# Loading the first block's indices by themselves, and issuing the K chunks one by one behind the gathers

## The chip, the core and the metric

The kernel runs on one core of a Trainium2 chip. The metric is device time in microseconds (us), the median of several executions. Only one core is used, so there is no other core to wait for.

## What is computed

The kernel is the upper part of a recommendation model for a batch of 1024. For each sample, 32 embedding rows of 64 floats are looked up in 32 tables, one row per table. All 496 pairs of different features (i < j) are combined by a bilinear form with a 64x64 matrix of their own, and the results go through a small three-layer network:

```python
e = jnp.stack([tbl_0[ids[:, 0]], tbl_1[ids[:, 1]], ..., tbl_31[ids[:, 31]]], axis=1)   # 1024 x 32 x 64
z = jnp.sum(e, axis=-1)                                                                # 1024 x 32
outer = jnp.einsum('bpd,pde,bpe->bp', e[:, II, :], kernels, e[:, JJ, :])               # 1024 x 496
h = jnp.concatenate([z, outer, dense_ctx], axis=1)                                     # 1024 x 544
h = jnp.maximum(h @ W_top1 + b_top1, 0.0)
h = jnp.maximum(h @ W_top2 + b_top2, 0.0)
y = h @ W_top3
```

## The kernel before

**Blocks and pairs.** The batch is cut into 4 blocks of 256 samples (two chunks of 128). Within a block the 32 features are taken two at a time, as 16 "pairs of features", from the highest pair down. Pair n of the whole run (0 to 63) belongs to block n // 16. For each pair GpSimd (POOL) issues four indirect DMAs (line 285: two features by two chunks of samples). Each fetches 128 rows of 256 bytes, by a column of indices in `ids_all`, into one of 8 slots of `x_nat`. A pair is complete when its slot's semaphore `s_gather[slot]` has counted all four. POOL issues all 256 gathers in one loop; only the reuse of a slot makes it wait (line 280).

**The transpose.** TensorE (PE) waits for a complete pair (line 371), transposes it with two matmuls (line 378), and ScalarE (ACT) copies the result into `x2` (line 301).

**The units.** A unit is one matmul pair with two 64x128 slices of K, the bilinear matrices (lines 398 and 400); two units make a "super" s, of which a block has 64. VectorE (DVE) multiplies the outcome by the other feature (lines 348 and 352), and PE sums over the partitions with a selector matrix (line 416). A super can run only when the pairs that it needs have been transposed, and the first supers need few pairs: the work is triangular.

**K.** K is 8 MB and stays in SBUF as 16 chunks of 512 KB, each of 8 units, that is of four supers: chunk c serves supers 4c to 4c+3. In block 0 the first super of each chunk waits for that chunk's own semaphore (line 386). SyncE's queue (SP) issues all 16 chunk loads at the start, one after another and without any wait (lines 252 and 253), then the two biases and W_top3 (lines 254 to 256), then W_top1 with 1280 KB and W_top2 with 512 KB (lines 257 and 258). These weights are first used in the network at the end. The K loads and the weight loads share one queue.

**The indices.** All the indices, 128 KB, are one load on ACT's queue (line 292). POOL waits for it before the first gather (line 274).

**The order of the work on PE** is a list written out by a small planner (lines 178 to 208) before the program runs. It assumes that pair n can be taken at 8.0 + 5.1 (n+1) of its time units, a super costs 0.95 and a round of sums 1.0. PE follows this list strictly in order. Its beginning, with P for a pair's transposes, u for a super and s for a round of sums, is:

```
P0 P1 P2 u0 P3 u1 u2 u3 P4 u4 u5 P5 u6 u7 P6 u8 u9 u10 s0-s3 P7 u11 u12 u13 P8 u14 u15 u16 s4-s6
P9 u17-u20 P10 u21 u22 s7-s9 P11 u23-u27 P12 u28 s10-s12 P13 u29-u33 P14 u34 s13-s15 u35 P15 ... P22 u58 u59 u60
```

After block 3's supers come the last sums and the network's three layers, on PE with ACT and DVE for the evictions.

Of the kernel before, what the change touches and what calls it, by code (L numbers as in the profile page):

```python
# [6 lines left out]
F = 32  # L7
D = 64
NF = F // 2
# [7 lines left out]
CHUNKS = W // PART  # L17
# [75 lines left out]
def build(nc, ids, tables, kmat, dense_t, w1, b1, w2, b2, w3, out):  # L93
# [6 lines left out]
    X_SLOTS = 16 // CHUNKS  # L100
# [2 lines left out]
    N1, N2 = H1 // PART, H2 // PART  # L103
    OTHER_LEAD = 3
    SUM_LAG = 3
    SUM_BATCHES = [4, 3, 3, 3, 3]
    assert sum(SUM_BATCHES) == ROUNDS_A_Z

    with ExitStack() as ctx:
        def sb(name, shape, dt=fp32):  # L110
            return ctx.enter_context(nc.sbuf_tensor(name, shape, dt))

        def sem(name):
            return ctx.enter_context(nc.semaphore(name))
# [9 lines left out]
        ids_all = sb("ids_all", [PART, HALVES * BT * F], i32)  # L124
# [12 lines left out]
        z_ps = ctx.enter_context(nc.psum_tensor("z_ps", [PART, HB], fp32))  # L137
        xt_ps = ctx.enter_context(nc.psum_tensor("xt_ps", [PART, HB], fp32))

        s_ids = sem("ids_loaded")  # L140
        s_small = sem("small_loaded")
        s_w = sem("mlp_weights_loaded")
        s_k = [sem(f"k_loaded{c}") for c in range(K_CHUNKS)]
# [2 lines left out]
        s_gather = [sem(f"gathered{n}") for n in range(X_SLOTS)]  # L146
# [14 lines left out]
        GATHERED = 16 * 2 * CHUNKS  # L161
# [5 lines left out]
        def pair_m(n):  # L167
            return n // NF, NF - 1 - n % NF

        def x2_of(b):  # L170
            return x2[:, b % X_BLOCKS]

        def pairs_needed(s):
            return s // S * NF + NF - min(a for a, _ in SUPERS[s % S])
# [6 lines left out]
        while units < ALL_S:  # L181
# [7 lines left out]
            elif pairs_needed(units) <= pairs:  # L189
# [6 lines left out]
                now += UNIT  # L196
                if units - SUM_LAG >= A_ROUND * (rounds + SUM_BATCHES[batches % len(SUM_BATCHES)]):
                    for _ in range(SUM_BATCHES[batches % len(SUM_BATCHES)]):
                        plan.append(("sum", rounds))
# [22 lines left out]
        def z_done_half(h, gen):  # L222
            return max(z_done(b, gen) for b in range(h * SUB, h * SUB + SUB))

        def block_cols(b):
            return slice(b * W, b * W + W)

        def cols(h):
            return slice(h * HB, h * HB + HB)
# [6 lines left out]
        def bank(q):  # L236
            q = q % BANKS
            return (xt_ps[:, :], *(t_ps[:, n // 2, n % 2 * HB:n % 2 * HB + HB] for n in range(2 * T_SLOTS)), z_ps[:, :])[q]


        def by_act(q):
            return q % 2 == 0

        def evicted(q):

            return len([k for k in range(q + 1) if by_act(k)]), len([k for k in range(q + 1) if not by_act(k)])
# [2 lines left out]

        @block.sync  # L250
        def _(sp):
            for c in range(K_CHUNKS):
                sp.dma_start(k_sb[:, c * K_HALF:c * K_HALF + K_HALF], kmat[c]).then_inc(s_k[c], 16)
            sp.dma_start(b1_sb[:, :], b1).then_inc(s_small, 16)
            sp.dma_start(b2_sb[:, :], b2).then_inc(s_small, 16)
            sp.dma_start(w3_sb[:, :], w3).then_inc(s_small, 16)
            sp.dma_start(w1_sb[:, :, :], w1).then_inc(s_w, 16)
            sp.dma_start(w2_sb[:, :, :].rearrange("p (t k) n -> p t (k n)", t=2), w2).then_inc(s_w, 16)
            for h in range(HALVES):

                sp.wait_ge(s_zout, z_done_half(h, None))
                sp.dma_start(z_sb[DENSE_ROW:DENSE_ROW + DENSE, LAST_Z, cols(h)], dense_t[:, cols(h)])\
                    .then_inc(s_dense[h], 16)
            sp.wait_ge(s_hact, evicted(len(LAYERS) - 1)[0])
            sp.wait_ge(s_hdve, evicted(len(LAYERS) - 1)[1])
            sp.dma_start(out, y_sb[:, :]).then_inc(s_out, 16)
            sp.wait_ge(s_out, 16)

        @block.gpsimd
        def _(pool):  # L270
            pool.wait_ge(s_const, 1)
            nc.gpsimd.affine_select(out=ident[:, :], in_=ident[:, :], compare_op=ALU.not_equal, fill=1.0,
                                    base=0, pattern=[[-1, PART]], channel_multiplier=1).then_inc(s_ident, 1)
            pool.wait_ge(s_ids, 16)
            for n in range(PAIRS):
                b, m = pair_m(n)
                slot = n % X_SLOTS
                if n >= X_SLOTS:

                    pool.wait_ge(s_xt, n - X_SLOTS + 1)  # L280
                for r in range(2):
                    f = 2 * m + r
                    for c in range(CHUNKS):
                        at = (b * CHUNKS + c) * F + f
                        nc.gpsimd.indirect_dma_start(  # L285
                            x_nat[:, slot, c, D * r:D * r + D], None, tables[f],
                            bass.IndirectOffsetOnAxis(ap=ids_all[:, at:at + 1], axis=0),
                        ).then_inc(s_gather[slot], 16)

        @block.scalar  # L290
        def _(act):
            act.dma_start(ids_all[:, :], ids).then_inc(s_ids, 16)
            for what, n in plan:
                if what == "pair":
                    b, m = pair_m(n)
                    if b >= X_BLOCKS:

                        act.wait_ge(s_prod, (b - X_BLOCKS + 1) * S)
                        act.wait_ge(s_xsum, b - X_BLOCKS + 1)
                    act.wait_ge(s_xt, n + 1)  # L300
                    nc.scalar.copy(x2_of(b)[:, m, :], xt_ps[:, 0:W]).then_inc(s_x2, 1)  # L301
                elif what == "other":
                    b, k = n // S, ALL_INNER.index(n)
                    a = SUPERS[n % S][0][0]
                    act.wait_ge(s_x2, pairs_needed(n) - 1)
                    if k >= O_SLOTS:

                        act.wait_ge(s_t, ALL_INNER[k - O_SLOTS] + 1)
                    nc.scalar.copy(x_other[D:PART, k % O_SLOTS, :, :], x2_of(b)[0:D, a + 1:a + 2 * SUB:2, :])\  # L309
                        .then_inc(s_other, 1)  # L310
                elif what == "embedding sums":
                    act.wait_ge(s_xsum, n + 1)
                    nc.scalar.copy(z_sb[:, LAST_Z, block_cols(n)], xt_ps[:, 0:W]).then_inc(s_zout, 1)
                elif what == "sum" and n % ROUNDS_A_Z == ROUNDS_A_Z - 1:
                    b, gen = n // ROUNDS, n % ROUNDS // ROUNDS_A_Z
                    act.wait_ge(s_sum, n + 1)
                    nc.scalar.copy(z_sb[:, gen * SUB:gen * SUB + SUB, block_cols(b)],  # L317
                                   z_ps[:, :].rearrange("p (j b) -> p j b", b=W)).then_inc(s_zout, 1)
            act.wait_ge(s_small, 48)
            for q, (layer, h, n) in enumerate(LAYERS):  # L320
                if not by_act(q):
                    continue
                act.wait_ge(s_layer, q + 1)
                if layer == 3:
                    nc.scalar.copy(y_sb[0:1, cols(h)], bank(q)[0:1, :]).then_inc(s_hact, 1)
                else:
                    bias, dst = (b1_sb, h1_sb) if layer == 1 else (b2_sb, h2_sb)
                    nc.scalar.activation(dst[:, n, cols(h)], bank(q), RELU, bias=bias[:, n:n + 1]).then_inc(s_hact, 1)

        @block.vector  # L330
        def _(dve):
# [5 lines left out]
            for s in range(ALL_S):  # L337
                b, units = s // S, SUPERS[s % S]
                if s >= P_SLOTS:

                    dve.wait_ge(s_sum, (s - P_SLOTS) // A_ROUND + 1)
                dve.wait_ge(s_t, s + 1)
                dst = prod[:, s % P_SLOTS, :].rearrange("p (r j b) -> p r j b", r=2, b=W)
                src = t_ps[:, s % T_SLOTS, :].rearrange("p (r j b) -> p r j b", r=2, b=W)
                if units[0][1] is None:
                    a = units[0][0]
                    xj = x2_of(b)[:, a:a + 2 * SUB, :].rearrange("p (j r) b -> p r j b", r=2)
                    nc.vector.tensor_tensor(dst, src, xj, ALU.mult).then_inc(s_prod, 1)  # L348
                else:
                    for at, m, step, n in runs([m for _, m in units]):  # L350
                        xj = x2_of(b)[:, m:m + step * (n - 1) + 1:step, :].unsqueeze(1).broadcast_to([PART, 2, n, W])
                        last = nc.vector.tensor_tensor(dst[:, :, at:at + n, :], src[:, :, at:at + n, :], xj, ALU.mult)  # L352
                    last.then_inc(s_prod, 1)
# [186 lines left out]
```

## Time and profile before

| | us |
|---|---|
| runs of the kernel before (three) | 486.45, 486.73, 486.78 |
| median | 486.73 |
| the profiled execution, its own time | 486.58 |
| its span, first to last instruction | 484.8 |
| PE busy with matmuls | 451.1 (93% of the span) |
| DVE busy | 300.4 (62%) |
| POOL busy with issuing gathers | 242.8 (50%) |
| ACT busy | 45.2 (9%) |

How to read it: the span is 1.8 us shorter than the execution's own time, which also holds what lies before the first and after the last instruction. Times in rows are us from the span's start. PE is the matrix engine's matmul queue and PEld its weight loads, which overlap it. A bracket at the end of a row of the timeline, such as [0.75 <-DMA x_nat], is how long the engine was idle just before it and what ended that. A busy share says little here by itself, since stages differ: what counts is which wait ends last in each stage.

### The profile page before, as it was taken

The page shows a single profiled execution, that of the slowest core. Times are in us where ns is not written, and L with a number is a line of the kernel's source. Part 1 is how long each engine was busy: PE and PEld are TensorE (multiplying, and loading weights), DVE is VectorE, ACT ScalarE, POOL GpSimd, SP SyncE. Part 2 cuts the span into 40 slices and gives each one's busy share as a digit, 9 for nine tenths or more (in the row PEclk, how much of TensorE's full clock was granted, in tenths as well). Part 3 has the DMA queues.
Part 4 walks back from the last instruction along what each step waited for, and adds up shares of the span by engine and source line. Part 5 has one row for each costly group of instructions (what it writes and reads, how often), then busy time and mean ns, then how long its engine had stood idle before and what let it go on. Part 6 is the DMA issues. An engine that isn't in the chain of part 4 may idle for free.

```text
span 484.8 us, 8199 instructions
## 1 busy us (share of the span) xinstructions
PE 451.1 (93%) x3448; PEld 260.9 (54%) x3448; DVE 300.4 (62%) x267; ACT 45.2 (9%) x100; POOL 242.8 (50%) x261
## 2 busy tenths in 40 slices
PE   0178999999999999999999999999999999999997
PEld 0045665656665566556646555665566556553442
DVE  0037687576887568786848867786868778821011
ACT  1010101100111001001110010011100000000111
POOL 5777777777777777777777777760000000000000
PEclk9999999999999999999999999999999999999999
DMA  8961111111111111111111111110000000000000
GB/s 319 386 215 28 28 26 28 29 26 28 27 26 28 28 29 29 28 29 25 28 28 26 28 28 25 28 26 4 1 1 0 1 2 1 1 0 0 1 0 0
DMA packets 11461, 19.35 MB, mean 40 GB/s; under 512 B 4865, under 2 KB 4993, under 8 KB 11298
## 3 DMA queue, kind: packets, MB, share of 16 engines
q0 software_dynamic: 8192, 8.40, 7.5%
q1 hardware_dynamic: 3090, 10.30, 5.6%
q8 instruction: 28, 0.46, 0.4%
q10 hardware_dynamic: 144, 0.13, 0.2%
q14 instruction: 7, 0.06, 0.0%
HBM read 18.81 MB, written 0.00 MB: 39 GB/s over the span
## 4 chain that ended last, share of the span: by engine, by line
PE 57%; POOL 30%; issue 10%; DMA 2%; ACT 0%; DVE 0%; ACTq 0%
POOL x_nat L285 30%; PE t_ps L398 27%; PE z_ps L416 14%; PE t_ps L449 5%; PE t_ps L400 2%; PE t_ps L476 2%; PE xt_ps L378 2%; DMA x_nat<-in_tbl,ids_all 1%; PE xt_ps L449 1%; PE z_ps L449 1%; PE xt_ps L425 1%; DMA ids_all<-in_ids 1%; PE t_ps L485 1%; PE xt_ps L476 1%; ACT x L301 0%
## 5 line engine op out<-in xcount | busy, mean ns | idle before, releaser
L352 DVE TENSOR_TENSOR prod<-t_ps,x 128x1024 f32<-128x1024 f32 x240 | 277.0, 1217 | 119.1 <-PE t_ps L400 119.1
L285 POOL DMA_INDIRECT x_nat<-in_tbl,ids_all x256 | 242.3, 947 | 81.0 <-issue 77.1
L398 PE MATMUL t_ps<-x,k_sb 64*128 64x256 f32 x1024 | 252.9, 390 | 3.1 <-ACT x L301 1.9
L400 PE MATMUL t_ps<-x,k_sb 64*128 64x256 f32 x960 | 240.5, 392 | 0.0
L398 PEld LDWEIGHTS t_ps<-x,k_sb 64*128 64x128 f32 x1024 | 181.4, 188 | 58.2 <-issue 38.3
L400 PEld LDWEIGHTS t_ps<-x,k_sb 64*128 64x128 f32 x960 | 169.6, 188 | 0.0
L416 PE MATMUL z_ps<-prod,select 128*32 128x512 f32 x1024 | 118.2, 596 | 0.0
L416 PEld LDWEIGHTS z_ps<-prod,select 128*32 128x32 f32 x1024 | 29.2, 109 | 66.4 <-issue 42.7
L378 PE MATMUL xt_ps<-ident,x_nat 128*128 128x128 f32 x128 | 29.0, 309 | 26.1 <-DMA x_nat<-in_tbl,ids_all 25.5
L301 ACT COPY x<-xt_ps 128x256 f32<-128x256 f32 x64 | 23.9, 373 | 263.3 <-PE xt_ps L378 253.7
L378 PEld LDWEIGHTS xt_ps<-ident,x_nat 128*128 128x128 f32 x128 | 13.2, 144 | 61.1 <-issue 40.8
L348 DVE TENSOR_TENSOR prod<-t_ps,x 128x1024 f32<-128x1024 f32 x16 | 19.5, 1219 | 14.3 <-PE t_ps L400 14.3
L363 DVE TENSOR_SCALAR k_sb<-t_ps,b_sb 128x512 f32<-128x512 f32 x5 | 3.8, 751 | 37.7 <-PE t_ps L449 25.5
L449 PE MATMUL t_ps<-z_sb,w_sb 128*128 128x512 f32 x60 | 26.2, 594 | 0.0
L449 PEld LDWEIGHTS t_ps<-z_sb,w_sb 128*128 128x128 f32 x60 | 11.3, 190 | 14.7 <-issue 14.7
L400 PE MATMUL t_ps<-x_other,k_sb 64*128 64x256 f32 x64 | 17.5, 394 | 0.0
L317 ACT COPY z_sb<-z_ps 128x512 f32<-128x512 f32 x8 | 4.7, 586 | 134.7 <-PE z_ps L416 134.7
L400 PEld LDWEIGHTS t_ps<-x_other,k_sb 64*128 64x128 f32 x64 | 11.5, 191 | 0.0
L476 PE MATMUL t_ps<-k_sb,w_sb 128*128 128x512 f32 x24 | 10.5, 593 | 0.0
L309 ACT COPY x_other<-x 64x512 f32<-64x512 f32 x16 | 9.8, 616 | 0.4
L425 PE MATMUL xt_ps<-x,select 128*32 128x256 f32 x128 | 7.7, 382 | 2.0 <-ACT x L301 2.0
L476 PEld LDWEIGHTS t_ps<-k_sb,w_sb 128*128 128x128 f32 x24 | 4.6, 190 | 5.7 <-issue 5.7
(25 smaller groups left out, 35.8 us busy)
## 6 DMA issues: line engine op xcount, KB each, us to landing
k_sb<-in_kmat SPq DMA_DIRECT2D x16, 512.0 KB, 10.5
x_nat<-in_tbl,ids_all POOLq DMA_INDIRECT x256, 2.4
w_sb<-in_w SPq DMA_DIRECT2D x1, 1280.0 KB, 15.1
w_sb<-in_w SPq DMA_DIRECT2D x1, 512.0 KB, 15.5
ids_all<-in_ids ACTq DMA_DIRECT2D x1, 128.0 KB, 3.8
z_sb<-in_dense_t SPq DMA_DIRECT2D x2, 32.0 KB, 1.7
b_sb<-in_b SPq DMA_DIRECT2D x1, 2.0 KB
b_sb<-in_b SPq DMA_DIRECT2D x1, 1.0 KB
```

The lines of the kernel that those rows point to most:

```text
L285: nc.gpsimd.indirect_dma_start(x_nat[:, slot, c, D * r:D * r + D], None, tables[f], bass.IndirectOffsetOnAxis(ap=ids_all[:, at:at + 1], ax ...
L301: nc.scalar.copy(x2_of(b)[:, m, :], xt_ps[:, 0:W]).then_inc(s_x2, 1)
L309: nc.scalar.copy(x_other[D:PART, k % O_SLOTS, :, :], x2_of(b)[0:D, a + 1:a + 2 * SUB:2, :])\
L348: nc.vector.tensor_tensor(dst, src, xj, ALU.mult).then_inc(s_prod, 1)
L352: last = nc.vector.tensor_tensor(dst[:, :, at:at + n, :], src[:, :, at:at + n, :], xj, ALU.mult)
L378: last = nc.tensor.transpose(xt_ps[:, c * PART:c * PART + PART], x_nat[:, slot, c, :], ident[:, :])
L398: nc.tensor.matmul(t_ps[:, s % T_SLOTS, j * W:j * W + W], k_sb[0:D, at], x2_of(b)[0:D, a, :], start=True, stop=True)
L400: last = nc.tensor.matmul(t_ps[:, s % T_SLOTS, HB + j * W:HB + j * W + W], k_sb[D:PART, at], second, start=True, stop=True)
L416: last = nc.tensor.matmul(z_ps[ROWS * c:ROWS * c + ROWS, :], selector(k), prod[:, s % P_SLOTS, c % 2 * HB:c % 2 * HB + HB], start=(k == 0) ...
L425: last = nc.tensor.matmul(xt_ps[ROWS * c:ROWS * c + ROWS, 0:W], selector(k), x2_of(b)[:, m, :], start=(k == 0), stop=(k == NF // 4 - 1))
L449: last = nc.tensor.matmul(bank(q), w1_sb[:, zt, n * PART:n * PART + PART], z_sb[:, zt, cols(h)], start=(zt == order[0][0]), stop=(zt == or ...
L476: last = nc.tensor.matmul(bank(q), w2_sb[:, k, n * PART:n * PART + PART], h1_sb[:, k, cols(h)], start=(k == 0), stop=(k == N1 - 1))
```

## The change

It does three things. (1) The index load on ACT's queue is split: the columns of block 0 (32 KB, rows of 256 bytes) are loaded first, ACT waits for them, and then the other 96 KB are loaded; there are now two semaphores, and POOL waits for the first before pair 0 and for the second before pair 16. (2) SP waits for the first index load before it issues any K chunk. (3) SP issues K chunks 0 and 1, and then chunk c only when pair c-2 has been gathered completely. What SP has behind the K chunks (biases, W_top3, W_top1, W_top2) is not touched and so stands behind chunk 15, which waits for pair 13.

```diff
+    K_AHEAD = 2
...
-        s_ids = sem("ids_loaded")
+        s_ids = [sem(f"ids_loaded{n}") for n in range(2)]
...
         @block.sync
         def _(sp):
+
+            sp.wait_ge(s_ids[0], 16)
             for c in range(K_CHUNKS):
+                if c >= K_AHEAD:
+                    n = c - K_AHEAD
+                    sp.wait_ge(s_gather[n % X_SLOTS], GATHERED * (n // X_SLOTS + 1))
                 sp.dma_start(k_sb[:, c * K_HALF:c * K_HALF + K_HALF], kmat[c]).then_inc(s_k[c], 16)
             sp.dma_start(b1_sb[:, :], b1).then_inc(s_small, 16)
             sp.dma_start(b2_sb[:, :], b2).then_inc(s_small, 16)
...
-            pool.wait_ge(s_ids, 16)
             for n in range(PAIRS):
                 b, m = pair_m(n)
                 slot = n % X_SLOTS
+                if n % NF == 0 and b < 2:
+                    pool.wait_ge(s_ids[b], 16)
                 if n >= X_SLOTS:
...
         @block.scalar
         def _(act):
-            act.dma_start(ids_all[:, :], ids).then_inc(s_ids, 16)
+            act.dma_start(ids_all[:, 0:CHUNKS * F], ids[:, 0:CHUNKS * F]).then_inc(s_ids[0], 16)
+            act.wait_ge(s_ids[0], 16)
+            act.dma_start(ids_all[:, CHUNKS * F:], ids[:, CHUNKS * F:]).then_inc(s_ids[1], 16)
```

## Rows read from the trace of the kernel before

**Rows 1.** The page: engine PE, and GB/s in 40 slices of 12.1 us.

```profile
PE 451.1 (93%) x3448; PEld 260.9 (54%) x3448; DVE 300.4 (62%) x267; ACT 45.2 (9%) x100; POOL 242.8 (50%) x261
...
GB/s 319 386 215 28 28 26 28 29 26 28 27 26 28 28 29 29 28 29 25 28 28 26 28 28 25 28 26 4 1 1 0 1 2 1 1 0 0 1 0 0
```

**Rows 2.** Chain that ended last: start us, us, what.

```profile
0.74 3.79 DMA ids_all<-in_ids
4.81 1.09 POOL x_nat L285
...
188.83 2.35 DMA x_nat<-in_tbl,ids_all
```

**Rows 3.** Timeline of POOL, last gathers of pairs 0, 1 and 14.

```profile
8.71 0.95 POOL L285 DMA_INDIRECT x_nat<-in_tbl,ids_all  x1 [0.31 <-issue]
...
13.71 0.95 POOL L285 DMA_INDIRECT x_nat<-in_tbl,ids_all  x1 [0.30 <-issue]
...
78.75 0.95 POOL L285 DMA_INDIRECT x_nat<-in_tbl,ids_all  x1 [0.30 <-issue]
```

**Rows 4.** Timeline of PE, transposes of pairs 0, 1, 3 and 14.

```profile
15.12 0.66 PE L378 MATMUL xt_ps<-ident,x_nat 128*128 128x128 f32 x2 [15.12 <-DMA x_nat<-in_tbl,ids_all]
19.16 0.69 PE L378 MATMUL xt_ps<-ident,x_nat 128*128 128x128 f32 x2 [3.38 <-DMA x_nat<-in_tbl,ids_all]
...
29.82 0.69 PE L378 MATMUL xt_ps<-ident,x_nat 128*128 128x128 f32 x2 [2.27 <-DMA x_nat<-in_tbl,ids_all]
...
81.85 0.44 PE L378 MATMUL xt_ps<-ident,x_nat 128*128 128x128 f32 x2
```

**Rows 5.** Timeline of PEld, the same transposes for pairs 14, 36, 42 and 46.

```profile
81.85 0.20 PEld L378 LDWEIGHTS xt_ps<-ident,x_nat 128*128 128x128 f32 x2 [0.33 <-issue]
...
191.22 0.20 PEld L378 LDWEIGHTS xt_ps<-ident,x_nat 128*128 128x128 f32 x2 [0.47 <-DMA x_nat<-in_tbl,ids_all]
...
221.27 0.20 PEld L378 LDWEIGHTS xt_ps<-ident,x_nat 128*128 128x128 f32 x2 [0.75 <-DMA x_nat<-in_tbl,ids_all]
...
241.19 0.20 PEld L378 LDWEIGHTS xt_ps<-ident,x_nat 128*128 128x128 f32 x2 [0.40 <-DMA x_nat<-in_tbl,ids_all]
```

**Rows 6.** Windows: stretch, length, busy time by engine, PEclk, DMA share, GB/s.

```profile
1.80:2.20 0.40, 0.00 (x0) 0.00 (x0) 0.00 (x0) 0.40 (x1) 0.00 (x0) 1.00 1.41 46
2.20:2.60 0.40, 0.00 (x0) 0.00 (x0) 0.00 (x0) 0.24 (x1) 0.00 (x0) 1.00 0.00 0
2.60:3.00 0.40, 0.00 (x0) 0.00 (x0) 0.00 (x0) 0.00 (x0) 0.00 (x0) 1.00 0.74 279
...
25.00:30.40 5.40, 2.66 (x10) 1.55 (x10) 1.23 (x1) 0.94 (x2) 4.18 (x5) 1.00 1.03 379
...
333.20:333.40 0.20, 0.20 (x4) 0.18 (x4) 0.20 (x1) 0.00 (x0) 0.00 (x0) 1.00 0.20 72
```

**Rows 7.** The timeline of SP and the page's DMA issues.

```profile
332.38 0.32 SPq L262 DMA_DIRECT2D z_sb<-in_dense_t  x1
...
w_sb<-in_w SPq DMA_DIRECT2D x1, 1280.0 KB, 15.1
w_sb<-in_w SPq DMA_DIRECT2D x1, 512.0 KB, 15.5
...
z_sb<-in_dense_t SPq DMA_DIRECT2D x2, 32.0 KB, 1.7
```

**Rows 8.** Line 253's issues: ns min/median/max, first and last start.

```profile
L253 SPq DMA_DIRECT2D k_sb<-in_kmat x16: 403/458/966, 0.7 to 8.6; - x16
```

**Rows 9.** Timeline of PE, unit matmuls before and after 34.5 us.

```profile
33.69 0.63 PE L398 MATMUL t_ps<-x,k_sb 64*128 64x256 f32 x1
...
34.11 0.63 PE L398 MATMUL t_ps<-x,k_sb 64*128 64x256 f32 x1
...
35.17 0.38 PE L398 MATMUL t_ps<-x,k_sb 64*128 64x256 f32 x1
...
35.39 0.38 PE L398 MATMUL t_ps<-x,k_sb 64*128 64x256 f32 x1
```

## The prediction

> **What bounds the kernel now.** The page comes first: PE is busy for 93% of the span, and the DMA traffic is heavy in the first three slices only (some 30 us), after which the gathers alone run at about 28 GB/s [rows 1]. So PE's order of work sets the end, and the question is what PE waits for. The chain of waits, read from its start, begins with the index load: issued at 0.74, landed 3.79 us later at 4.53, first gather at 4.81; from there it runs through POOL's gathers, one every 1.25 us, and only leaves them at 188.83, where a gather's landing (2.35 us after its issue) releases PE [rows 2]. That looks like a kernel bound by POOL for 190 us. The two timelines correct this: PE takes pair 14 with no idle time at 81.85 [rows 4]. Its weight loads show 0.33 us ahead of such a transpose when nothing is late; at pair 36 they show 0.47, at 42 0.75 and at 46 0.40 [rows 5]. The gathers hold PE up there by 0.14 + 0.42 + 0.07 = 0.63 us in all. The two are nearly even: PE is full, and the gathers run just ahead of it. Hence two numbers decide what a change at the start is worth: how much earlier every gather comes, and how much later a single pair may come before PE feels it.
>
> For pair 14 the second is this. Its last gather is issued at 78.75 [rows 3] and by the 2.35 us lands at 81.10; PE takes it 0.75 us later, of which some 0.04 is PE's own reaction. So it may be 0.71 us late before PE waits, and the next 0.63 us only eat up the later waits: 1.34 us of slack against the end.
>
> **The change, part by part.**
>
> *The split index load.* Every gather follows the index load in a fixed rhythm, so if it lands earlier by some D, so does everything on POOL. Bounds: 128 KB took 3.79 us [rows 2] beside the K loads; the nearest uncrowded row, 32 KB of dense inputs, took 1.7 [rows 7]. So D lies between 0 and 2.1. What of the 3.79 was crowding? Between 1.8 and 2.2 us the DMA engines are fully occupied while 46 GB/s move, between 2.2 and 2.6 nothing is recorded as moving, and from 2.6 on data flows at 279 GB/s and more [rows 6]. A first stall thus lasts until about 2.6, before K data flows; I take it that a lone load meets it too. What follows I take from the dense load: issued at 332.38 [rows 7], its data is in the window from 333.2 [rows 6], and it lands at 332.38 + 1.7 = 334.08, some 0.88 after that. So the new load lands near 2.6 + 0.88 = 3.48, and D = 4.53 - 3.48 = 1.05.
>
> The Trainium skill, "DMA: Bandwidth & Descriptors", section "Anatomy of one DMA — SWDGE (gpsimd) path", fits a DMA as 2.0 us plus bytes over 436 GB/s, there for the other issuing path; an estimate by it for 32 KB is 2.08 us after issue, D = 1.71, and the sum below would end at 486.6. No row here shows a load from ACT without K beside it, so the trace neither confirms nor refutes this; my sum keeps the stall that the windows show.
>
> *The other 96 KB* are needed by pair 16, 64 gathers or 80 us later; ACT's wait holds up only its own first copy, which waits for pair 0 anyway. POOL's second wait is met long before. Nothing.
>
> *K chunks in drips.* Chunks 0 and 1 leave at about 3.5 and are first used behind pairs 2 and 4, at some 20 and 30 us. Chunk c leaves when pair c-2 has landed, but in PE's order its first super stands behind pair 6 for chunk 2 (issued at pair 0), behind pair 13 for chunk 8 (issued at pair 6), behind pair 22 for chunk 15 (issued at pair 13). That is at least five pairs, 25 us, for a load of about 3 us: 512 KB at 379 GB/s [rows 6] is 1.4, and starting and landing take the dense load's 1.7. What covers the waits is this lead; without it PE would stand 3 us at each chunk. Do the drips disturb the gathers? Chunk c starts at the landing of a pair, its data flows from 0.8 to 2.2 us after that; the next pair's last gather is issued 5.0 - 2.35 = 2.65 after it. The pair lands with its last gather, so it doesn't meet the chunk.
>
> *The first pairs.* Under the full K load pair 0's last gather, issued at 8.71, let PE start at 15.12: 6.4 us instead of 2.35; pair 1's, 13.71 to 19.16, 5.4; pair 3's, issued eight gathers after that at 23.7, to 29.82, 6.1 [rows 3, 4]. That goes: pairs 0 to 3 come four to five us earlier. But after pair 3 PE would then wait for gathers that come only D earlier, so it is worth no more than D at the end.
>
> *What is moved without being named: the weight loads.* W_top1 and W_top2 stand behind chunk 15 on SP's queue. Before, they were over within the first three slices [rows 1]. Now SP waits at chunk 15 for pair 13, whose last gather is issued 5.0 us ahead of pair 14's, at 73.75, and lands at 76.10, less D: 75.05. Then six loads follow at 0.46 us each [rows 8]: chunk 15, three small ones, W_top1 issued at 75.1 + 4 x 0.46 = 76.9, W_top2 at 77.4. Data starts 0.8 later, at 77.7, and 1792 KB [rows 7] at 379 GB/s [rows 6] last 4.8 us, to 82.5. Pair 14's last gather is issued at 78.75 - 1.05 = 77.70: into the middle of it. Its price is bounded by 0 and by pair 0's 6.4 - 2.35 = 4.0 us. I take the smallest delay seen under full load, pair 1's (19.16 - 0.04 - 13.71 - 2.35 = 3.06), since this load lasts 5 us only. Pair 15's last gather is issued 5.0 us later, at 82.7, behind it.
>
> **The sum.** Pair 14 lands at 81.10 - 1.05 + 3.06 = 83.11, and PE takes it at 83.15, 1.30 later than before. PE, which has been free of the late first pairs and so is D ahead of 81.85 or more, 80.8 at the latest, stands idle for 2.3 us or a little more. From there all later gathers are D earlier and PE 1.30 later, so the later waits of 0.63 vanish: 1.30 - 0.63 = +0.67 us. As a formula: the larger of 0 and (delay - 1.34), minus D. On the profiled execution's 486.58 that gives 487.25, say 487.3; this execution is 0.15 under the median of the runs. A difference under 0.2% (0.97 us) can hardly be told from none: forecast, no change that can be measured, with a lean to slower.
>
> **The rivals.**
>
> A. *The weights don't delay the gather* (chance 0.14). If the delay is under 1.34 us, the end comes D earlier: 485.5, just past the bound. For it: the traffic is short, and the gather belongs to a queue of its own. Against it: the 5.4 to 6.4 us of [rows 3, 4], in which it had one too. The Trainium skill, "DMA: Bandwidth & Descriptors", section "Queues, rings and completion order", says that each DMA engine goes round the queues that have work, a packet at a time; by that rule a gather would be held up by little more than a packet at each turn. By it, case A; the trace of before speaks against so small a delay, if not against the turns themselves.
>
> B. *The index load has no stall when alone* (0.13): D near 2.1, with the collision as it is: 1.72 - 2.1, 486.2; without the collision 484.5.
>
> C. *Slower* (0.18): the delay is the 4.0 us of pair 0, or the index load gains nothing (D = 0; the change doesn't do what it says). 4.0 - 1.34 - 1.05 = +1.6, or 1.72 - 0 = +1.7: 488.2. It decides from a delay of 1.34 + 1.05 + 0.97 = 3.36 us on, not far from my 3.06. For it: two of the three pairs in [rows 4] waited that long. Against it: the traffic ends at 82.5, so the gather can't land much after 83.4.
>
> D. *PE's clock falls in the gaps* (0.07). Its unit matmuls followed each other at 0.42 us before 34.5 us and at 0.22 after [rows 9], half and full pace (1.2 and 2.4 GHz), while the granted clock reads 1.00. From pair 3 at 29.82 on PE had some 4.7 us of work before it came to full pace; half of that lost again in the gap ahead of pair 14 is 2.3 us: 489.6. Against it: no stretch after 34.5 us shows the slow pace, though none has such a gap either.
>
> **How the numbers follow.** The forecast keeps 0.48, with delays of 2.6 to 3.4 us and D of 0.9 to 1.2: 486.6 to 487.7. The range reaches down to A and up to C, 485.4 to 488.3; D and the ends of B and C stay out. Faster by over 0.2%: most of A and B's end, 0.17. Slower: C, D and the forecast's upper edge, 0.26. Between them 0.57.
>
> **What would show it.** In the changed kernel's timeline: the first gather near 3.8 instead of 4.81; pairs 0 to 3 landing 2.4 us after their last issue; W_top1 and W_top2 in the DMA row at 75 to 83 us, at over 350 GB/s; PE idle for 2 to 3 us, put down to a gather, at pair 14 (near 83) and no waits for gathers after it; no wait of PE for K. The prediction is wrong if pair 14 comes without a wait, if the first gather starts before 3.2 or after 4.5, or if PE's unit matmuls go back to a pace of 0.42 us.

## The result, and the profile after

In 20 executions each, the changed kernel takes 488.04 us (median) and the kernel before 486.77: a ratio of 1.0034, 95% interval 1.0019 to 1.0048. It is slower by more than the 0.2% that can be told. But the median describes it badly: it lies between two groups, where no execution is. The kernel before lies within 486.45 to 487.18; the changed one falls into groups, given here with the mean granted clock of the execution (the kernel before shows 1.000 in all 54 executions that ran beside the experiments below):

```
486.47 to 487.34   10 executions   clock 0.996 (6), 0.989 (4)
488.74 to 489.21    4 executions   clock 0.993
490.39 to 491.08    6 executions   clock 0.993 (1), 0.990 (4), 0.989 (1)
```

The profiled execution belongs to the last group: 490.53, span 488.7. Read in the order of the prediction:

The page's issues with sizes and us to landing, for the index loads, the K chunks and the weights:

```profile
k_sb<-in_kmat SPq DMA_DIRECT2D x16, 512.0 KB, 3.3
...
w_sb<-in_w SPq DMA_DIRECT2D x1, 1280.0 KB, 6.9
w_sb<-in_w SPq DMA_DIRECT2D x1, 512.0 KB, 8.7
ids_all<-in_ids ACTq DMA_DIRECT2D x1, 96.0 KB, 3.4
...
ids_all<-in_ids ACTq DMA_DIRECT2D x1, 32.0 KB, 1.8
```

The first index load lands 1.8 us after its issue, not 3.79 [rows 2]. The timelines of POOL (the first gather, and pair 14's last), SP (the last of the small loads, W_top1, W_top2) and PE (pairs 5, 6 and 14) follow:

```profile
2.82 1.09 POOL L292 DMA_INDIRECT x_nat<-in_tbl,ids_all  x1 [1.29 <-DMA ids_all<-in_ids]
...
76.68 0.95 POOL L292 DMA_INDIRECT x_nat<-in_tbl,ids_all  x1 [0.30 <-issue]
...
75.70 0.43 SPq L262 DMA_DIRECT2D w_sb<-in_w  x1
76.17 0.43 SPq L263 DMA_DIRECT2D w_sb<-in_w  x1
76.65 0.43 SPq L264 DMA_DIRECT2D w_sb<-in_w  x1
...
34.10 0.44 PE L387 MATMUL xt_ps<-ident,x_nat 128*128 128x128 f32 x2 [0.36 <-DMA x_nat<-in_tbl,ids_all]
...
38.95 0.44 PE L387 MATMUL xt_ps<-ident,x_nat 128*128 128x128 f32 x2 [1.95 <-DMA x_nat<-in_tbl,ids_all]
...
83.95 0.69 PE L387 MATMUL xt_ps<-ident,x_nat 128*128 128x128 f32 x2 [4.30 <-DMA x_nat<-in_tbl,ids_all]
```

The gathers start at 2.82 instead of 4.81, 1.99 earlier. W_top1 is issued at 76.17, half a microsecond before pair 14's last gather, and PE then stands idle for 4.30 us and takes pair 14 at 83.95 instead of 81.85 [rows 4], although that gather was issued 2.07 earlier than before [rows 3]. The chain of waits names the same step as its longest piece, 7.23 us from issue to landing:

```profile
76.68 7.23 DMA x_nat<-in_tbl,ids_all
83.91 0.04 issue
83.95 0.69 PE xt_ps L387 x2
```

And one more thing stands in these rows: the two transposes at 83.95 take 0.69 us, as in the first 30 us of the kernel before, and not 0.44 [rows 4]. The windows (columns as in [rows 6]) show why:

```profile
37.00:39.00 2.00, 0.05 (x2) 0.05 (x1) 1.54 (x2) 0.00 (x0) 1.56 (x2) 1.00 0.14 36
...
79.66:83.95 4.29, 0.00 (x0) 0.00 (x0) 2.10 (x2) 0.00 (x0) 3.30 (x4) 0.79 0.82 319
...
83.00:84.00 1.00, 0.05 (x1) 0.05 (x1) 0.00 (x0) 0.00 (x0) 0.87 (x1) 0.50 0.38 115
...
88.00:89.00 1.00, 1.00 (x8) 0.20 (x4) 0.00 (x0) 0.00 (x0) 0.87 (x1) 0.50 0.12 33
89.00:91.00 2.00, 2.00 (x20) 0.74 (x14) 0.00 (x0) 0.39 (x1) 1.52 (x2) 1.00 0.16 39
```

While PE has no matmul at all, from 79.66 to 83.95, the granted clock falls, and it stays at half (1.2 GHz) until about 89. At pairs 5 and 6 PE is idle too (0.36 and 1.95 us), but in this execution the clock stays at 1.00 there (37 to 39). Some 4.9 us of PE's work behind pair 14 are done at half pace, which costs 2.4. The sum closes: pair 14 2.10 later, less the 0.63 of later waits, plus 2.4, is 3.9; measured against the profiled execution of before it is 490.53 - 486.58 = 3.95.

### The profile page after: what moved, and what is told of

The parts are those of the page before. It is cut to its first block, busy times and chain, and to the rows that moved or that the text cites. A ratio compares the mean times of both kernels' runs of the same rounds, so it can differ in the third digit from the quotient of the medians.

```text
span 488.7 us, 8201 instructions
## 1 busy us (share of the span) xinstructions
PE 454.5 (93%) x3448; PEld 262.0 (54%) x3448; DVE 300.4 (61%) x267; ACT 45.2 (9%) x100; POOL 242.6 (50%) x261
## 4 chain that ended last, share of the span: by engine, by line
PE 82%; POOL 11%; issue 4%; DMA 2%; ACT 0%; DVE 0%; ACTq 0%; POOLq 0%
PE t_ps L407 41%; PE z_ps L425 21%; POOL x_nat L292 11%; PE t_ps L458 5%; PE xt_ps L387 4%; PE t_ps L409 3%; PE t_ps L485 2%; PE xt_ps L434 2%; DMA x_nat<-in_tbl,ids_all 1%; PE xt_ps L458 1%; PE z_ps L458 1%; PE t_ps L494 1%; PE xt_ps L485 1%; DMA ids_all<-in_ids 0%; ACT x L310 0%
```

## The experiments

Two theories stood at the start: the weights, moved behind pair 13, delay pair 14 (and PE's clock falls in that gap); or the drips, SP's new waits and the split themselves cost time. Times are medians with the lowest and highest; the medians of the kernel before, run beside each set, were 486.71 to 486.76.

**Weights early** (e1_weights_early).

```diff
             for c in range(K_CHUNKS):
+                if c == K_AHEAD:
+                    ...   # b1, b2, W_top3, W_top1, W_top2 as below, taken away there
                 if c >= K_AHEAD:
```

> The changed kernel, with the biases, W_top3, W_top1 and W_top2 issued between chunk 1 and chunk 2 instead of behind chunk 15. Theory (the weights delay pair 14's last gather): the first gather stays near 2.82, pair 14 is taken without a long wait near 79.9 to 80.5, no fall of the granted clock at 82 to 89, and the whole gains what the gathers are earlier: 4.81 - 2.82 = 1.99, so 484.8, in a narrow band. Pair 0 may land 1 to 4 us late, which costs nothing. Rival (the drips themselves, the waits of SP or the split cost the time): 487 to 490 in a wide band as in the changed kernel.

Measured: 485.39 (484.30 to 486.86), ratio 0.9962 (0.9949 to 0.9976). The weights are most of the loss. But the band is not narrow, and pair 14 isn't its cause; in the profile of the 486.86 execution the idle time and the slow pace now stand at pairs 5 and 6 (timeline of PE, then windows):

```profile
34.09 0.44 PE L388 MATMUL xt_ps<-ident,x_nat 128*128 128x128 f32 x2 [1.17 <-DMA x_nat<-in_tbl,ids_all]
...
39.10 0.69 PE L388 MATMUL xt_ps<-ident,x_nat 128*128 128x128 f32 x2 [1.21 <-DMA x_nat<-in_tbl,ids_all]
...
34.00:36.00 2.00, 1.45 (x12) 1.12 (x14) 0.45 (x1) 0.37 (x1) 1.54 (x2) 0.99 0.58 123
36.00:38.00 2.00, 1.88 (x10) 1.00 (x6) 1.30 (x2) 0.00 (x0) 1.39 (x3) 0.50 0.53 189
...
46.00:48.00 2.00, 2.00 (x20) 0.48 (x16) 1.05 (x1) 0.00 (x0) 1.39 (x3) 0.95 0.72 260
```

With the K traffic in drips the first pairs land 2.4 us after their issue, PE has done its few early supers before the next pair comes, and its clock falls from 36 to 46 us. A fall need not cost much: two executions with a mean clock of 0.996 took 484.30 and 484.46, though without a profile of them its place is not shown.

**The split without the drips** (e2_split_no_drip).

```diff
-                if c >= K_AHEAD:
-                    n = c - K_AHEAD
-                    sp.wait_ge(s_gather[n % X_SLOTS], GATHERED * (n // X_SLOTS + 1))
```

> The changed kernel without the waits for pairs: all 16 chunks and then the weights are issued at once, as before, but only when the first block's indices have landed. Theory: first gather near 2.82, pairs 0 to 4 land 5 to 6.4 us after their last issue as before, the weights are over by some 33 us, pair 14 is not touched: 1.99 earlier than before, 484.8. Rival (the split or SP's wait for it costs something): 486.5 or more. If the early crowding mattered to the end, the time would lie above that of the kernel with the weights early, by up to 1 us.

Measured: 484.39 (484.30 to 484.61), ratio 0.9952 (0.9938 to 0.9965); once more as g4_split_no_drip_again:

> The quick kernel once more, beside the one with the later plan and for a closer ratio: 484.3 to 484.7 in a band of half a microsecond, the granted clock at 1.00 from its first rise on.

484.39 (484.23 to 484.47), ratio 0.9950 (0.9936 to 0.9964). It beats both kernels, and its granted clock is 1.00 in all ten executions. The gain is 2.3 to 2.4, not 1.99: the gathers also keep a slightly quicker rhythm. The last of the 256 starts at 321.3 instead of 323.9, which is 2.6 earlier, in the before and this kernel's groups by tile (ns min/median/max, first and last start):

```profile
L285 POOL DMA_INDIRECT x_nat<-in_tbl,ids_all x256: 941/947/1090, 4.8 to 323.9; - x128
```

```profile
L289 POOL DMA_INDIRECT x_nat<-in_tbl,ids_all x256: 940/944/1087, 2.8 to 321.3; - x128
```

Where the 0.6 us on the way come from stays open. The crowding of pairs 0 to 3 costs nothing at the end, as forecast: with drips and early weights, and the clock at 1.000, the best executions are no quicker (484.24 to 484.50, g1 below).

**The whole index load, but first** (e3_ids_first_whole; the kernel before, with one line).

```diff
         def _(sp):
+            sp.wait_ge(s_ids, 16)
```

> The kernel before, with one wait more: SP issues nothing until the whole index load (128 KB) has landed. It tells the split from the mere order. Theory (the 3.79 us of the index load were mostly crowding by K): it lands 2.0 to 2.3 us after its issue, the first gather is near 3.2, and the time is 1.5 to 1.7 us below before, 485.1 to 485.3. Rival (the size made it slow, only the split helps): it lands near 3.5, and the time is within 0.4 us of before.

Measured: 484.67 (484.53 to 484.70), ratio 0.9957 (0.9944 to 0.9971). The 128 KB land 2.0 us after their issue. So the order is worth 2.1 us, and the split another 0.3, of which 0.2 are the landing (1.8 us against 2.0).

**Only the weights late** (f3_weights_late_only: the quick kernel, that is the split without the drips, with one wait for pair 13 ahead of the biases).

```diff
+            sp.wait_ge(s_gather[13 % X_SLOTS], GATHERED * (13 // X_SLOTS + 1))
             sp.dma_start(b1_sb[:, :], b1).then_inc(s_small, 16)
```

> The quick kernel with all 16 K chunks issued at once behind the first index load (484.4), in which only the biases and W_top3, W_top1, W_top2 are made to wait for pair 13, as they do in the changed kernel. Theory (the place of the weights is the loss): pair 14 is taken at 82.5 to 84 after an idle time of 2.5 to 4.3 us, and the time goes from 484.4 to between 486.5 and 490.6, depending on whether the clock falls there. Rival (the drips of K are the loss, and the weights hardly matter): within 0.5 us of 484.4.

Measured: 488.57 (486.73 to 489.91), ratio 1.0036 (1.0025 to 1.0047), which is the changed kernel's loss in the first 20 executions, from this one line. Its groups are the cleanest of all, since nothing disturbs the start:

```
486.73, 487.00     2 executions   clock 1.000
488.45 to 488.79   7 executions   clock 0.996
489.88 to 489.91   3 executions   clock 0.993
```

Against 484.39, the late gather alone costs 2.3 to 2.6 us, and the clock's fall some 1.6 or 3.0 more. In two of twelve executions the clock did not fall. Its profiled execution (489.91) has pair 14's gather landing 6.04 us after its issue (chain) and the fall behind it (timeline, windows):

```profile
76.59 6.04 DMA x_nat<-in_tbl,ids_all
...
82.67 0.69 PE L385 MATMUL xt_ps<-ident,x_nat 128*128 128x128 f32 x2 [3.10 <-DMA x_nat<-in_tbl,ids_all]
...
80.00:82.00 2.00, 0.00 (x0) 0.00 (x0) 1.68 (x2) 0.00 (x0) 1.39 (x3) 1.00 0.93 367
...
84.00:86.00 2.00, 2.00 (x12) 0.76 (x12) 0.52 (x1) 0.00 (x0) 1.62 (x2) 0.50 0.16 32
86.00:88.00 2.00, 2.00 (x16) 0.54 (x12) 0.71 (x1) 0.00 (x0) 1.39 (x3) 0.50 0.11 17
88.00:90.00 2.00, 2.00 (x18) 0.42 (x12) 0.00 (x0) 0.02 (x1) 1.70 (x2) 0.74 0.21 41
```

**Filling the gap at pair 14** (e4_busy_gap with 12 matmuls, f2_busy_gap_6 with 6; the results are not read).

```diff
+                if n == 14:
+                    pe.wait_ge(s_x2, n)
+                    for _ in range(12):
+                        nc.tensor.matmul(xt_ps[:, W:2 * W], k_sb[0:D, 0:PART], x2_of(0)[0:D, NF - 1, :],
+                                         start=True, stop=True)
                 pe.wait_ge(s_gather[slot], GATHERED * (n // X_SLOTS + 1))
```

> The changed kernel with 12 matmuls without use (results unread, some 2.6 us) on PE ahead of its wait for pair 14, so that the idle gap there is 2 us or less. Theory (a large part of the loss is PE's clock falling in the gap): pair 14 still lands at 82.4 to 84, the granted clock stays at 1.00 from 82 to 90, and the runs are 486.7 to 488.3; the runs of 488.7 and more are gone. Rival (the loss is the late gather alone): the clock makes no difference, and the runs still spread from 486.5 to 491.

Measured: 490.70 (489.32 to 492.05), a miss. I had priced a filling matmul at 0.22 us, the pace of the rows in [rows 9]. But each matmul of the source stands in the trace as two such rows (x24 for the 12), 0.44 us together, and PE comes out of the 12 without a wait for the gather:

```profile
79.79 5.34 PE L383 MATMUL xt_ps<-x,k_sb 64*128 64x256 f32 x24
85.06 0.44 PE L392 MATMUL xt_ps<-ident,x_nat 128*128 128x128 f32 x2
```

PE takes pair 14 at 85.06, 3.21 later than before; less 0.63 that is 489.2, and the profiled execution took 489.32. The sum holds; the clock isn't tested. The other four executions took 490.68 to 492.05; without a profile, what they lost more stays open.

> The changed kernel with 6 matmuls without use ahead of PE's wait for pair 14. In the kernel with 12 each of them took 0.44 us and the 12 took 5.3 us, longer than the gap, so that PE reached pair 14 at 85.06 and the filling itself set the time; 6 take 2.7 us and end near 82.4, before the landing near 83.9. Theory (the clock falls in the gap): granted clock 1.00 from 82 to 90, pair 14 at 82.5 to 84, the runs 486.6 to 488.3, none at 490. Rival (the late landing alone, or the filling still too long): as many runs at 489 to 491 as in the changed kernel.

Measured: 488.04 (488.02 to 490.93). Five of seven are within 488.02 to 488.08, with clock 0.996, and one of those is the profiled one; two are at 489.20 and 490.93. In the profile the clock falls early (half after 40 us), PE therefore comes at 81.18 and its filling ends at 83.86; from 82 to 90 the clock is not lowered. (83.86 - 81.85) - 0.63 = +1.4 gives 488.0. So in this execution the clock stayed up over the filled gap. The four that share its time and mean clock suggest the same; the two exceptions, without a profile, stay open.

**The changed kernel again** (f1_changed_again).

> The changed kernel once more, for a second profile of the same program. Theory (two causes add up: pair 14's late landing, always there, and PE's clock falling in one of two places, in the gap ahead of pair 14 or in the short gaps at pairs 5 to 7): in every execution pair 14 is taken 1 to 2.2 us later than before (82.8 to 84.0 instead of 81.85); executions without a fall at pair 14 end near 486.5 to 488.2, those with one near 488.7 to 491. Rival (only the clock varies and pair 14 lands in time in the quick executions): a profile of 487 or less shows pair 14 taken before 81.85.

Measured: 486.56 (485.48 to 490.56), ratio 1.0002 (0.9985 to 1.0019): nine executions at 485.5 to 486.8 and three at 488.9 to 490.6. In this set the changed kernel is as quick as the kernel before: the loss of the first set is a matter of how many executions fall into the upper groups, ten of 20 there and three of 12 here. Its profile (489.08) has a fall in either place, and pair 14 taken at 83.20: 1.35 later, less 0.63, plus 1.6 for the clock (pair 15 follows 6.8 us behind pair 14, and 5.2 in the kernels with filling), gives 488.9. My limit of 82.8 to 84.0 for every execution can't hold: by the sum, 485.5 needs pair 14 in PE at about 81.4. How late the gather is differs between executions as well.

**Half the weights, or the small loads, early** (f4_w2_early: W_top2 ahead of chunk 2; g2_small_early: biases and W_top3 there).

> The changed kernel with W_top2 (512 KB) alone moved ahead of chunk 2, so that 1280 KB instead of 1792 KB are in the way of pair 14. Theory A (the gather waits until nearly all the queued traffic has been moved): pair 14 lands 1.3 us earlier than in the changed kernel, near 82.6, and the runs without a fall of the clock end near 486.9 or less. Theory B (a gather is held up by some fixed amount of traffic ahead of it, less than the whole): it lands within 0.5 us of the changed kernel's 83.9. Either way the runs lie between the changed kernel and the one with all the weights early (484.3 to 486.9).

Measured: 486.64 (484.89 to 490.91). In the profile (490.91) pair 14's gather lands 7.31 us after its issue, as late as in the changed kernel, with 1280 KB in its way instead of 1792. That speaks against theory A, but it is one profile, of the slowest of 11 executions. Others are quicker than any of the changed kernel's 32 (484.89 against 485.48), so whether fewer bytes help in some stays open.

> The changed kernel with only the two biases and W_top3 (rows of 4 to 16 bytes, 4 KB in all) moved ahead of chunk 2; W_top1 and W_top2 stay behind chunk 15 and are issued 1.4 us earlier. In the changed kernel the DMA rate dips to 122 and 79 GB/s between 77 and 78 us, where these small loads meet the start of W_top1. Theory A (the small loads make the dip, and with it a part of the delay): no dip, W_top1 over by some 79.5 instead of 83.4, pair 14 lands near 82 or earlier. Theory B (the dip belongs to the start of W_top1, as the first index load had one): the dip stays, at 75.5 to 77, and pair 14 lands 6 to 7 us after its last issue as before, or up to 1.4 us earlier. The time is 484.5 to 490.5 either way.

Measured: 486.95 (486.61 to 488.25), ratio 1.0010 (1.0001 to 1.0019). The windows of the changed kernel, then the issue of chunk 15 and the windows with the small loads early:

```profile
76.50:77.00 0.50, 0.50 (x8) 0.46 (x6) 0.50 (x1) 0.00 (x0) 0.32 (x1) 1.00 0.97 369
77.00:77.50 0.50, 0.50 (x8) 0.35 (x7) 0.50 (x2) 0.00 (x0) 0.50 (x1) 1.00 0.90 122
77.50:78.00 0.50, 0.50 (x8) 0.50 (x8) 0.50 (x1) 0.00 (x0) 0.20 (x2) 1.00 0.63 79
```

```profile
74.98 0.33 SPq L263 DMA_DIRECT2D k_sb<-in_kmat  x1
...
75.00:75.50 0.50, 0.50 (x8) 0.13 (x4) 0.27 (x1) 0.00 (x0) 0.20 (x2) 1.00 0.00 0
75.50:76.00 0.50, 0.50 (x8) 0.00 (x0) 0.00 (x0) 0.00 (x0) 0.50 (x1) 1.00 0.74 33
76.00:76.50 0.50, 0.50 (x8) 0.23 (x4) 0.00 (x0) 0.00 (x0) 0.36 (x1) 1.00 0.21 41
76.50:77.00 0.50, 0.50 (x5) 0.47 (x6) 0.00 (x0) 0.40 (x2) 0.33 (x1) 1.00 0.71 275
77.00:77.50 0.50, 0.50 (x8) 0.45 (x6) 0.00 (x0) 0.50 (x1) 0.50 (x1) 1.00 0.96 389
```

In the changed kernel the dip comes after chunk 15 has run at 369 GB/s. Here nothing falls again once the traffic runs; the low stretch from 75 to 76.5 is its start, behind the issue of chunk 15. So the dip went with the small loads, as theory A has it; but pair 14's gather still lands 6.05 after its issue, at 82.72, as theory B has it. With the 6.58 and 7.23 of the changed kernel's two profiles beside it, what of the delay belongs to the small loads stays open.

**Filling the early gaps** (g1_early_fill: weights early, with 2 and 4 such matmuls ahead of the waits for pairs 5 and 6, as above).

> The kernel with the weights early (drips kept, 484.3 to 486.9), with 2 matmuls without use ahead of PE's wait for pair 5 and 4 ahead of that for pair 6 (0.9 and 1.8 us), where its profile shows PE idle for 1.2 us each and the granted clock at half from 35.4 to 45.7. Theory (with the weights out of the way, what is left of the spread is the clock falling in these gaps, which the drips open because the first pairs come early): the granted clock stays at 1.00 from its first rise on, and the runs are 484.2 to 484.7. Rival (the spread comes from elsewhere, such as the chunks' arrival): they spread over 2 us as before.

Measured: 484.50 (484.24 to 485.85). Three executions with clock 1.000 take 484.24 to 484.50, as quick as the kernel without drips; two with 0.996 take 485.45 and 485.85. In the profiled one of these PE was still idle for 0.82 us at pair 6, and the clock fell just behind it. What remains of the drips' cost is the clock, here 1.0 to 1.6 us when it falls.

**The plan one super later** (g3_plan_later: 9.0 for 8.0 as the planner's start).

> The quick kernel (split index load, no drips, 484.4) with the planner's start moved from 8.0 to 9.0, so that each pair is taken about one super later in PE's order. Its waits for gathers behind pair 3 sum to some 0.5 us. Theory (these are what is left to gain from the gathers): 483.8 to 484.4. Rival (PE then lacks pairs for its supers at the start): 484.4 to 485.5.

Measured: 484.34 (484.18 to 484.54), the quick kernel's time. This start gains nothing.

## Why the prediction was wrong

The verdict, "no change that can be measured", was wrong: the 20 executions are slower by 0.34%. (The second set of 12 shows no change, by its own mix of the same groups.) That the range held the median was luck: the median lies between two groups, and the ten executions of the upper groups (488.74 and more) lie above the range. Two of the three signs named against the prediction came: the first gather at 2.82, before 3.2, and PE's unit matmuls back at a pace of 0.42 us (from 85 us on in the profile). The mechanism that it put at the centre, the weights in front of pair 14's last gather, was there at the place named: the one wait of f3 brings the loss, and without it (e2, g4) no execution is over 484.61. Three terms were not right.

- *The index load.* "A first stall thus lasts until about 2.6, before K data flows; I take it that a lone load meets it too": it doesn't. 32 KB land in 1.8 us and 128 KB in 2.0, so D was 1.99, not 1.05. The dense load's 1.7, one end of my bounds, was the right row. This was rival B's premise, priced at 0.13.
- *The delay of the late gather.* I took 3.06, the smallest of the rows, because the burst is short. The profiles show 3.7 to 5.0 (6.04, 6.05, 6.58, 7.23 and 7.31 less 2.35), three of the five above the 4.0 that I took for the upper bound. With both terms as measured, the formula gives 4.88 - 1.34 - 1.99 = +1.55 in the changed kernel's first profile and, with the same D, 4.23 - 1.34 - 1.99 = +0.90 in its second, where I had +0.67: the two errors pull in opposite ways and cancel in part. Why this delay is longer than that of pair 1 stays open.
- *PE's clock.* "*PE's clock falls in the gaps* (0.07)": this is the step that failed. It stood among the rivals, and the sum that gave the forecast put it at nothing. The ten executions of the upper groups lie some 2.0 and 3.6 us above the lowest group, and both profiles from those groups (490.53 and 489.08) show PE at half pace behind pair 14, which cost 2.4 and 1.6. The lowest group lies at 486.47 to 487.34, where the kernel before is: with these alone the verdict would have held. Its mean clocks (0.989 and 0.996) show that the clock fell there as well; without a profile of one, that it fell early and not at pair 14 is inferred. The price, 2.3, was right (2.4 in the profile); the chance was not, and rows could have told: PE's gap of 2.3 us and more was in my own sum, and no row showed full pace kept across such a gap. The Trainium skill, "TensorE: Matmul & The Clock Gate", section "HAM oscillation — how this bites in real kernels", describes this fall in waits for DMA, and the trace agrees: 0.50 from 83 to 89 us.

I also missed a second place for the same fall. "That goes: pairs 0 to 3 come four to five us earlier" was right for the gathers, but it opens gaps of 0.4 to 2.2 us at pairs 5 and 6, where the clock falls as well in some executions. Rival A, no delay at all, fell: a queue of its own didn't protect the gather (6 to 7.3 us against 2.35). The Trainium skill, "DMA: Bandwidth & Descriptors", section "Queues, rings and completion order", has each DMA engine take turns between the queues with work, a packet at a time; no run here shows the turns, but a delay as small as the prediction drew from them did not come. Confirmed were the 0.63 us of later waits (the sums above close within 0.2 us with it), that SP's waits for the chunks cost nothing by themselves (484.24 to 484.50 with them at clock 1.000, 484.23 to 484.61 without), and that no unit waits for K.

## What to carry to other kernels

A wait put into a queue moves everything behind it: here two weight loads that the change does not name landed on the last gather of pair 14. Put what is needed last ahead of the first wait (another queue was not tried), and where PE still lacks work at the start, as here, crowd the start with loads rather than the middle. The one-line order, indices before the bulk, was worth 2.1 us of the 2.3; dripping the bulk was worth nothing and in some executions cost the clock. And look at the mean granted clock of each execution before explaining a median: one program gave three groups of times here.

## What the runs showed that I had not expected

PE's clock can fall in gaps of 0.8 to 2.2 us between short pieces of work (0.50 from 36 to 46 us in the kernel with the weights early), not only in one gap of 3 to 4 us; and it need not: a gap of 1.95 us at the same place left it at 1.00 in the changed kernel's first profile. And a burst of loads behind a quiet stretch starts slowly: issued from 74.98 on, it moves at 0 to 41 GB/s until 76.5 and at 389 only from 77 on, so even a small burst is in the way for longer than its bytes say.
